# A GNN stack on one core: the dot product's plane scattered in two rounded parts, a fourth of the direction selections made in the first MLP

**Profile.** One profiled execution on the slowest core, in us unless ns is written; L12 is line 12 of the kernel. 1 busy time (PEld: TensorE's weight loads), 2 busy tenths in 40 slices (PEclk: granted clock), 3 DMA queues, 4 the chain that ended last, 5 costly groups with the idle time before them and its releaser, 6 DMA issues.

```text
span 164.8 us, 3325 instructions
## 1 busy us (share of the span) xinstructions
PE 158.6 (96%) x957; PEld 117.5 (71%) x957; DVE 127.6 (77%) x313; ACT 117.2 (71%) x312; POOL 103.1 (63%) x94
## 2 busy tenths in 40 slices
PE   6999999998999999899999999999999999999992
PEld 2267783744898998567567777777777787999751
DVE  1888959996396878657999999999999946646531
ACT  3475549847986768879779999999999961266101
POOL 3497292898997999497977677677677621000000
PEclk9999999999999999999999999999999999999999
DMA  5999999993998500000000670000000000000001
GB/s 135 319 398 370 419 427 427 421 383 67 421 347 313 227 2 0 0 4 0 0 2 2 199 314 0 0 0 0 0 0 4 0 0 0 4 0 0 4 0 64
DMA packets 5163, 21.73 MB, mean 132 GB/s; under 512 B 797, under 2 KB 1565, under 8 KB 3358
## 3 DMA queue, kind: packets, MB, share of 16 engines
q1 hardware_dynamic: 5054, 21.44, 34.2%
q10 hardware_dynamic: 96, 0.12, 0.3%
HBM read 21.30 MB, written 0.26 MB: 131 GB/s over the span
## 4 chain that ended last, share of the span: by engine, by line
PE 89%; POOL 3%; ACT 3%; DVE 1%; issue 1%; ACTq 0%
PE bank L1091 11%; PE bank L1052 9%; PE bank L937 8%; PE bank L977 5%; PE bank L1192 4%; PE bank L1106 4%; PE bank L1078 4%; PE bank L1082 4%; PE bank L1103 4%; PE bank L1093 4%; PE bank L917 3%; PE bank L955 2%; POOL ac_lo L412 2%; PE bank L1035 2%; PE bank L1037 2%; PE bank L945 2%
## 5 line engine op out<-in xcount | busy, mean ns | idle before, releaser
L412 POOL TENSOR_TENSOR ac_lo<-prod,ac_hi 128x512 fp32r<-128x512 f32 x31 | 39.9, 1288 | 14.1 <-ACT ac_hi L532 14.1
L502 ACT ACTIVATE ysel<-oh,cols 128x128 f32 (+1 forms) x96 | 31.2, 393 | 0.0
L1091 PE MATMUL bank<-ysel,prod 128*128 128x384 f32 x64 | 25.8, 485 | 0.0
L375 POOL TENSOR_SCALAR tpw<-tpw,cols 128x256 f32<-128x256 f32 x21 | 24.2, 1169 | 0.1
L532 ACT ACTIVATE ac_hi<-prod 128x512 fp32r<-128x512 f32 x31 | 19.4, 627 | 2.7 <-DVE prod L821 2.1
L344 POOL TENSOR_TENSOR rstd<-ve,neghalf 128x1 f32<-128x1 f32 x5 | 3.1, 614 | 28.2 <-DVE ve L616 28.2
L1093 PEld LDWEIGHTS bank<-oh,prod 128*128 128x128 f32 x64 | 12.1, 190 | 8.5
L438 ACT ACTIVATE tpw<-bank 128x512 f32<-128x512 f32 x29 | 15.5, 602 | 3.7 <-PE bank L937 3.5
L824 DVE TENSOR_TENSOR prod<-tdot,tpw 128x128 f32<-128x128 f32 x32 | 17.8, 555 | 0.0
L821 DVE TENSOR_TENSOR prod<-bank,tpw 128x384 f32<-128x384 f32 x32 | 17.3, 542 | 0.0
L1052 PEld LDWEIGHTS bank<-hT,w 128*128 128x128 f32 x128 | 15.3, 192 | 0.9 <-ACT hT L444 0.4
(11 more groups left out here) (182 smaller groups left out, 367.2 us busy)
## 6 DMA issues: line engine op xcount, KB each, us to landing
w<-in_w SPq DMA_DIRECT2D x8, 1024.0 KB, 20.6
l2w<-in_l2w SPq DMA_DIRECT2D x2, 2048.0 KB, 8.5
wqk<-in_wqk SPq DMA_DIRECT2D x2, 1024.0 KB, 6.9
src_i<-in_srow SPq DMA_DIRECT2D x2, 1024.0 KB, 6.3
wv<-in_wv SPq DMA_DIRECT2D x1, 1024.0 KB, 9.9
wout<-in_wout SPq DMA_DIRECT2D x1, 1024.0 KB, 13.6
brow<-in_brow SPq DMA_DIRECT2D x1, 512.0 KB, 10.7
xs<-in_x SPq DMA_DIRECT2D x1, 256.0 KB, 3.3
```

What stands on the lines that cost most here:

```text
L375: pool.tensor_scalar(tpw[:, c, 128:384], tpw[:, c, 128:384], cols[:, C_Y + 4 * c:C_Y + 4 * c + 1], None, ALU.mult).then_inc(y0_pool, 1)
L412: pool.tensor_tensor(ac_lo[b][:, :], prod[b][:, 1:5, :].rearrange("p q u -> p (q u)"), ac_hi[b][:, :], ALU.subtract).then_inc(ac_left, 1)
L502: last = act.activation(ysel[k][:, m, :], one, ACT.Copy, scale=y_of(c, m + 1))
L1091: pe.matmul(P[7][:, 0:384], p[:, 0, :], ysel[k][:, :, :].rearrange("p m n -> p (m n)"), start=first, stop=last, skip_group_check=True)
```

**Starting point.**

| what | before |
|---|---|
| time, median of 3 | 167.38 us (166.75 to 167.94) |
| the profiled execution's own time | 166.68 us |
| its span | 164.8 us |
| granted TensorE clock, mean | 0.999 |
| PE busy | 158.6 us (96%) |
| DVE busy | 127.6 us (77%) |
| ACT busy | 117.2 us (71%) |
| POOL busy | 103.1 us (63%) |
| share of TensorE in the chain that ended last | 89% |
| GpSimd's subtraction `ac_lo`, 128x512 | 31 of them, mean 1288 ns |
| ScalarE's rounding `ac_hi`, 128x512 | 31 of them, mean 627 ns |
| three steps of `ysel` in the loop, one after the other | 0.98 us |
| fp32r product of 256 columns in the second MLP, start to start | 0.12 us |

**Reference program.**

```python
# layer 0: masked attention with 8 heads, then the first MLP (512 -> 2048 -> 512)
xm = layer_norm(x + attn(x) @ w_out.T + b_out)
mlp = relu(xm @ w1.T + b1) @ w2.T + b2
# layer 1: messages over 4096 edges, 128 channels, a scalar and a vector part
x0, x1 = lin(x[:, :128], W_up0), lin(x[:, 128:], W_up1)     # x1: 128 channels x 3 directions
h = edge_attr_8
for W in (W_mlp1, W_mlp2, W_mlp3):                            # the radial MLP
    h = SILU_2MOM * silu(h @ W / sqrt(W.shape[0]))
w1, w2, w3, w4 = split(h @ W_mlp4 / 8, 4)
s0, s1, y0, y1 = x0[sender], x1[sender], edge_attr_4[:, :1], edge_attr_4[:, 1:4]
p1 = w1 * s0 * y0
p2 = (w2 * s0)[:, :, None] * y1[:, None, :]                   # the direction selections weigh this
p3 = w3[:, :, None] * s1 * y0[:, None, :]
p4 = w4 * einsum('eum,em->eu', s1, y1) / sqrt(3)              # the dot product
msg0, msg1 = segment_sum([p1, p4], receiver), segment_sum([p2, p3], receiver)
out = (msg0 @ W_out0, msg1 @ W_out1) / sqrt(256) / 10
# layer 2: GIN with a second MLP (512 -> 1024 -> 512)
out = relu(((1 + eps) * x + segment_sum(x[src], dst)) @ W1 + b1) @ W2 + b2 + x
```

**Patch.**

- D joins A and C: ScalarE rounds and GpSimd subtracts 640 columns in place of 512 (`split`), and one fp32r product of 256 columns scatters D's two parts side by side into a bank of its own. Rounding waits for all of a chunk's products. Only the last chunk's D is scattered in fp32. Two transposes behind the loop add D's two parts.
- The dot product's last sum is written to PSUM, not to SBUF.
- `ysel` of chunks 4, 8, ... 28 is made by VectorE in the first MLP, in one operation of 384 columns each. ScalarE makes the others.
- The two late scalings by y0 go from GpSimd to VectorE, between parts of its loop.
- The residual x is copied to the result banks by ScalarE, and `un` is added by VectorE; both were products of TensorE with the identity. The norms behind the loop are split between VectorE and ScalarE, and the output products are ordered anew.
- In the front, the radial MLP's pairs and a one-hot step stand in another order, with three warming products fewer. The second MLP's first weights are loaded late in the loop, to another place.

The diff without its context lines, declarations left out:

```diff
+EARLY = EC // UNROLL - 1
...
+        l2w1 = at("l2w1", o_tpw + 20 * chunk_bytes, [128, DB, F2], f32)
...
+        ysel_early = at("ysel_early", o_wv, [128, EARLY, 3, 128], f32)
...
-        xup_hi = at("xup_hi", o_w2, [128, D], f32r)
-        xup_lo = at("xup_lo", o_w2 + 2048, [128, D], f32r)
-        o = o_w2 + 4096
+        xup_hi = at("xup_hi", o, [128, D], f32r)
+        xup_lo = at("xup_lo", o + 2048, [128, D], f32r)
+        o += 4096
+        dmsg = at("dmsg", o, [128, 256], f32)
+        o += 1024
...
-        ac_hi = [at(f"ac_hi{i}", o + i * 2048, [128, 512], f32r) for i in range(UNROLL)]
-        o += UNROLL * 2048
-        ac_lo = [at(f"ac_lo{i}", o + i * 2048, [128, 512], f32r) for i in range(UNROLL)]
-        o += UNROLL * 2048
+        split = at("split", o, [128, UNROLL, 2, 640], f32r)
+        o += UNROLL * 5120
...
-            sp.wait_ge(proj_mm, 1)
-            sp.dma_start(l2w1[:, :, :], l2w1_d).then_inc(in_l2w1, 16)
...
+            sp.wait_ge(prod_ready, 28)
+            sp.dma_start(l2w1[:, :, :], l2w1_d).then_inc(in_l2w1, 16)
...
-                pool.tensor_tensor(ac_lo[b][:, :], prod[b][:, 1:5, :].rearrange("p q u -> p (q u)"), ac_hi[b][:, :],
+                pool.tensor_tensor(split[:, b, 1, :], prod[b][:, 1:6, :].rearrange("p q u -> p (q u)"), split[:, b, 0, :],
...
-                if c < len(y0_late):
-                    times_y0(y0_late[c])
...
-                act.wait_ge(ac_ready, c + 1)
-                act.activation(ac_hi[k][:, :], prod[k][:, 1:5, :].rearrange("p q u -> p (q u)"),
+                act.wait_ge(prod_ready, c + 1)
+                act.activation(split[:, k, 0, :], prod[k][:, 1:6, :].rearrange("p q u -> p (q u)"),
...
-            first_product(2, 2)
...
+            first_product(2, 2)
...
-                    weigh(i * UNROLL + k, k, False)
+                    if k:
+                        weigh(i * UNROLL + k, k, False)
...
+            act.wait_ge(prod_ready, EC)
+            act.activation(P[4][:, 0:256], xs[:, 0:256], ACT.Copy).then_inc(xs_laid, 1)
...
+            act.wait_ge(d_left, 1)
+            act.activation(P[5][:, 0:256], xs[:, 256:512], ACT.Copy).then_inc(xs_laid, 1)
...
-            act.activation(msgT[:, 7, :], P[7][:, 384:512], ACT.Copy, scale=3.0 ** -0.5).then_inc(msgT_act, 1)
...
+            act.wait_ge(dT_mm, 1)
+            act.activation(msgT[:, 7, :], P[1][:, 0:128], ACT.Copy, scale=3.0 ** -0.5).then_inc(msgT_act, 1)
...
+            def relu_half(n):
+                act.wait_ge(mean_ready, n)
+                act.activation(hn[:, 256:512], P[5][:, 0:256], ACT.Relu, bias=neg_mean[:, :]).then_inc(relu_act, 1)
+            relu_half(1)
...
-            act.activation(hT[:, 2:4, :], P[1][:, 0:256], ACT.Copy).then_inc(rst_ready, 1)
+            act.activation(hT[:, 2:4, :], P[1][:, 0:256], ACT.Copy).then_inc(rst_act, 1)
...
-            act.wait_ge(hT_ready, 4)
+            relu_half(2)
+            act.wait_ge(hT_ready, 5)
...
+            onehot(1, ohd, 0, 8)
...
-            for c in range(0, EC - POOL_OH, 8):
+            for c in range(8, EC - POOL_OH, 8):
...
+            dve.wait_ge(oh_ready, EC)
...
+                if j % 2 == 0 and j // 2 < EARLY:
+                    n = j // 2
+                    c = (n + 1) * UNROLL
+                    dve.tensor_tensor(ysel_early[:, n, :, :],
+                                      oh[:, c, :].bitcast(f32).unsqueeze(1).broadcast_to([128, 3, 128]),
+                                      cols[:, C_Y + 4 * c + 1:C_Y + 4 * c + 4].unsqueeze(2).broadcast_to([128, 3, 128]),
+                                      ALU.mult).then_inc(ysel_dve, 1)
...
-                dve.scalar_tensor_tensor(out=t[:, :], in0=g[:, 384:512], scalar=y_of(c, 3), in1=t[:, :],
+                whole = t[:, :] if first else P[4][:, k * 128:(k + 1) * 128]
+                dve.scalar_tensor_tensor(out=whole, in0=g[:, 384:512], scalar=y_of(c, 3), in1=t[:, :],
...
-                dve.tensor_tensor(p[:, 5, :], t[:, :], w[:, 3, :], ALU.mult).then_inc(prod_ready, 1)
+                dve.tensor_tensor(p[:, 5, :], whole, w[:, 3, :], ALU.mult).then_inc(prod_ready, 1)
...
-            dve.wait_ge(y0_pool, Y0_B + len(y0_by_pool) + len(y0_late))
-            with dve.Fori(1, EC // UNROLL) as i:
-                for k in range(UNROLL):
-                    messages(i * UNROLL + k, k, False)
+            dve.wait_ge(y0_pool, Y0_B + len(y0_by_pool))
+            for n, (lo, hi) in enumerate(((1, 4), (4, 7), (7, EC // UNROLL))):
+                with dve.Fori(lo, hi) as i:
+                    for k in range(UNROLL):
+                        messages(i * UNROLL + k, k, False)
+                if n < 2:
+                    times_y0(y0_late[n])
+                    dve.wait_ge(y0_in, len(y0_in_mlp) + len(y0_by_dve) + n + 1)
...
+            dve.wait_ge(scattered, EC - 1)
+            dve.tensor_copy(dmsg[:, :], P[5][:, 0:256]).then_inc(d_left, 1)
...
-            def relu_banks(made, relu_ready):
+            def relu_banks(made, order):
...
-                for g in range(2):
-                    dve.wait_ge(made, g + 1)
+                for n, g in enumerate(order):
+                    dve.wait_ge(made, n + 1)
...
-                stat(2)
-                for g in range(2):
-                    dve.tensor_scalar(hn[:, g * 256:g * 256 + 256], P[4 + g][:, 0:256], mv[:, 0:1], 0.0,
-                                      ALU.subtract, ALU.max).then_inc(relu_ready, 1)
+                link(dve.bn_aggr(mv[:, :], stats[:, 0:2, :].rearrange("p n s -> p (n s)")))
+                dve.tensor_scalar(neg_mean[:, :], mv[:, 0:1], -1.0, None, ALU.mult).then_inc(mean_ready, 1)
+                dve.tensor_scalar(ve[:, :], mv[:, 1:2], EPS, None, ALU.add).then_inc(var_ready, 1)
+                dve.tensor_scalar(hn[:, 0:256], P[4][:, 0:256], mv[:, 0:1], 0.0,
+                                  ALU.subtract, ALU.max).then_inc(relu_dve, 1)
...
-            relu_banks(l1_mm, relu2_ready)
+            relu_banks(l1_mm, (1, 0))
...
-            dve.wait_ge(relu2_ready, 2)
+            dve.wait_ge(relu_dve, 1)
+            dve.wait_ge(relu_act, 1)
...
-            dve.tensor_copy(hT[:, 0:2, :], P[0][:, 0:256].rearrange("p (b n) -> p b n", b=2)).then_inc(rst_ready, 1)
+            dve.tensor_copy(hT[:, 0:2, :], P[0][:, 0:256].rearrange("p (b n) -> p b n", b=2)).then_inc(rst_dve, 1)
+            dve.wait_ge(un_ready, 1)
+            for g in range(2):
+                dve.tensor_tensor(P[4 + g][:, 0:256], P[4 + g][:, 0:256], un[:, g * 256:g * 256 + 256],
+                                  ALU.add).then_inc(un_ready, 1)
...
-            relu_banks(down2_mm, relu3_ready)
+            relu_banks(down2_mm, (0, 1))
...
-            keep_clock(4, 3)
-            pe.wait_ge(in_wm, 16)
-            radial_pair(1, 0)
+            keep_clock(1, 3)
...
-            radial_pair(1, 1)
+            pe.wait_ge(in_wm, 16)
+            radial_pair(1, 0)
...
+                if b == 1:
+                    radial_pair(1, 1)
...
-                if b == 6:
+                if b == 5:
...
-                pe.wait_ge(ysel_ready, c + 1)
+                early = c >= UNROLL and k == 0
+                if early:
+                    pe.wait_ge(ysel_dve, c // UNROLL)
+                else:
+                    pe.wait_ge(ysel_ready, c + 1 if c < UNROLL else c + 1 - c // UNROLL)
+                y = ysel_early[:, c // UNROLL - 1, :, :] if early else ysel[k][:, :, :]
...
-                pe.matmul(P[7][:, 0:384], p[:, 0, :], ysel[k][:, :, :].rearrange("p m n -> p (m n)"),
-                          start=first, stop=last, skip_group_check=True)
-                d = pe.matmul(P[7][:, 384:512], p[:, 5, :], oh[:, c, :].bitcast(f32), start=False, stop=last,
-                              skip_group_check=True)
-                if last:
-                    d.then_inc(bd_done, 1)
+                b = pe.matmul(P[7][:, 0:384], p[:, 0, :], y.rearrange("p m n -> p (m n)"),
+                              start=first, stop=last, skip_group_check=True)
...
+                    b.then_inc(bd_done, 1)
+                    pe.matmul(P[1][:, 0:128], p[:, 5, :], oh[:, c, :].bitcast(f32), start=True, stop=False,
+                              skip_group_check=True)
...
-                pe.matmul(P[6][:, :], oh[:, c, :], ac_hi[k][:, :], start=first, stop=False,
+                pe.matmul(P[6][:, :], oh[:, c, :], split[:, k, 0, 0:512], start=first, stop=False,
...
-                pe.matmul(P[6][:, :], oh[:, c, :], ac_lo[k][:, :], start=False, stop=c == EC - 2,
-                          skip_group_check=True).then_inc(scattered, 1)
+                pe.matmul(P[6][:, :], oh[:, c, :], split[:, k, 1, 0:512], start=False, stop=c == EC - 2,
+                          skip_group_check=True)
+                pe.matmul(P[5][:, 0:256].rearrange("p (s u) -> p s u", s=2), oh[:, c, :], split[:, k, :, 512:640],
+                          start=first, stop=c == EC - 2, skip_group_check=True).then_inc(scattered, 1)
...
```

(77 more changed lines are left out.)

**Outcome.** New time over old: 1.0212, so slower.

The kernel after the change takes 170.94 us (median of 6, 170.60 to 171.34) against 167.26 us of before (median of 6 in the same comparison). The ratio is 1.0212, with a 95% interval of 1.0184 to 1.024: slower, and 4.4 us above the top of the predicted range. The profiled execution took 171.0 us, its span is 169.3 us. The granted TensorE clock is 1.0 in both profiles.

The account below looks back on a forecast made before the run. TensorE was taken to bound the edge loop. Loop -2.7, its start -0.6, early selections +0.4, front +0.45, behind the loop +0.3 - 0.7 - 0.2 sum to -3.05: from 167.4 to 164.4 us; predicted 164.5, range 162.8 to 166.5.

Parts of the forecast that it names:

- The late scalings' move: Edge loop: two GpSimd scalings of 0.96 us between its subtractions move to VectorE, with no cost there in the sum.
- The loop's start: First edge chunks: GpSimd loses two late scalings, but three subtractions of 1.6 us take most back; 0.6 us gained.
- The early selections: First MLP: seven selections on VectorE, one a pair of blocks, about 0.6 us each, fill it; 0.4 us charged.
- The loop's pace: Edge loop: a 0.12 us fp32r product replaces the 0.21 us plane; 1.70 us a chunk, about 2.7 us less over 28.
- The front: Before the first MLP: one radial pair moves from idle time in between the query products; 0.45 us lost.
- Behind the loop: After the edge loop: transposes and last product cost 0.3 us, residual product gives back 0.7, split final relu 0.2.
- The extra transposes: Behind the loop: the extra transposes together with the last product cost 0.3 us.
- the residual's move: Behind the loop: the moved residual product, 1.03 us, gives back 0.7 us.
- the final relu: Behind the loop: splitting the final relu gives back 0.2 us.
- The way to the other side: VectorE bounds first MLP (3 us lost), GpSimd's 1.8 us subtraction takes loop's gain: 169 us; slower by over 1%: 0.06.

**Why the prediction was wrong.**

The forecast was 164.5 us, and the kernel took 170.94 us, 2.1% slower than before (167.26 us).

**The main cause.** The change leaves or puts VectorE operations whose operands are all in SBUF beside GpSimd's subtractions, in places where other engines wait for them, and such an operation is held until the subtraction ends. With the two late scalings left out, the first four dot sums in PSUM and the seven early selections cut to one, the same kernel took 165.52 us, 5.4 us less than the change as it was made and 1.4% under the kernel before. Held operations account for the larger part: 2.4 us for the two late scalings and 2.2 us for the first four products of the dot sum, each by the kernel with that part alone changed. Six of the seven early selections account for 1.4 us.

**The late scalings' move, charged at nothing on VectorE.** This step failed. The prediction took the two scalings off GpSimd and did not price them where they went. There each was held to 1.61 us, let the engines behind it run dry, and the stretches with the two scalings lost 1.0 us and 1.2 us against the kernel that leaves them out, which took 168.55 us, 2.4 us less as a whole. With their result sent to PSUM they took 0.48 us and the kernel 168.38 us, as without them (0.7% and 0.6% over the kernel before). So it is the hold and not the work: VectorE has the time for the work itself.

**The loop's start, forecast as 0.6 us gained.** This step failed too, by 2.1 us: from the first gather to chunk 3's product with the rest of its rounded planes it took 13.17 us, 1.49 us more than before. The prediction had the right reason at hand, that the last product would no longer read two SBUF operands beside GpSimd. It missed that the first four chunks still do (`whole = t[:, :] if first`), and that the rounding now waits for that product where it had waited only for A and C. A hold that was off the path came onto it: 2.54 us a chunk. The hold itself stood in the profile of the kernel before, where 30 of 32 products ended 0.15 us behind a subtraction, at a mean of 0.56 us in place of 0.28. With the sum in PSUM for these chunks as well, this stretch took 11.08 us and not 13.17, which is the gain of 0.6 us that was forecast, and the kernel 168.73 us. The Trainium skill's page "SBUF — State Buffer", section "SBUF: two separate sides", says that VectorE and GpSimd share a pair of SBUF ports, which whichever starts first holds for its whole instruction; VectorE's operation is concerned when it has two SBUF inputs or runs in a two-port mode. The trace agrees: 1.30 us beside the subtraction and 0.28 us with one operand in PSUM. Beside GpSimd's one-hot selections it fits less well: there the splits, which read two SBUF operands, ended 0.33 us before the selection's recorded end. For the scaling, which reads a single tensor, the Trainium skill's page "VectorE: DVE Perf Modes", section "Why PSUM operands drop a tier", says that a PSUM operand rules out the mode that takes both ports; 0.48 us with the output in PSUM against 1.61 us agrees.

**The early selections, charged at 0.4 us.** The mechanism was right, the size was off: 1.46 us. VectorE did come to be full in the first MLP, 20.98 of the 22 us from 45 to 67 us. The selections took 0.61 us each, as estimated, but the splits beside them grew from a mean of 0.78 to 0.90 us: the last seven all ran beside GpSimd's one-hot selections and took 1.09 us each, against 0.68 us where nothing held them. The look-ahead hides the backlog while it grows, and the MLP's last blocks pay for it. With one selection in place of seven the kernel took 169.58 us. What seven give in the loop, where ScalarE then makes fewer, is 1.8 us, little more than they cost here.

**The loop's pace.** The mechanism was right, one fp32r product in place of the dot product's fp32 plane: 1.79 us a chunk fell to 1.68 us. Over the loop it was 2.2 us once nothing disturbs it; 2.7 us had been forecast, though the forecast's own 0.09 us a chunk over 28 chunks makes 2.5. Up to chunk 27 the loop gained 2.6 us, and the last three chunks gave 0.36 us back. ScalarE and GpSimd keep up only on the average: in a chunk that has a selection to make they need 1.76 us. With ScalarE making every selection the loop ran at 1.76 us from chunk 9 on, and the kernel took 166.26 us.

**The front.** The order of the radial products cost 0.16 us where 0.45 us was charged (0.15 to 0.39 us in the seven profiles of kernels with this front). The matmuls ahead of it took 1.06 us longer in the profile after; their code is the same, but one profile of the kernel before does not show that this is chance alone.

**Behind the loop.** From chunk 30's product with the rest of its rounded planes to the end 0.23 us were gained, where 0.6 us had been forecast. The extra transposes and the new order of the output products cost 0.47 us up to the second layer's first product, and the residual's move gave back 0.52 us there, not 0.7; the final relu gained its 0.2.

**The way to the other side** was named with one right half: VectorE did come to bound the first MLP. Its other half, a subtraction too long for the pace, came true only in the last chunks: at 1.57 us it let the loop run at 1.68 us, but without a gather beside it the last one took 1.75 us against 1.32 before, and TensorE waited 0.26 us in it for the subtraction.

**What to carry to other kernels.**

When an operation moves to another engine, price it beside what runs on the neighbour there: VectorE work with all operands in SBUF did not end before GpSimd's running subtraction had (0.28 us became 1.30, 0.56 became 1.61), and one operand or the output in PSUM ended that. A group's mean hides it: look for operations that always end a fixed time behind the neighbour's. When a wait is moved to a later producer, look whether that producer is sometimes held, and look at the loop's first iterations, which may take another branch than the steady ones. An engine that is 82% busy in a stage (VectorE, 17.9 us of 22 us in the first MLP before) has no room for another 4.3 us, even where the look-ahead hides the backlog at first.

**What the runs showed of the hardware.**

- VectorE's operation of 128x256 fp32, SBUF to SBUF, began 0.10 us behind a GpSimd subtraction of 1.57 us and ended at 108.86, 0.14 us after that subtraction. GpSimd itself was not slowed: it ran its next subtraction at once, 3.14 us for both.
- The same scaling with its result in PSUM took 0.48 us beside a running subtraction.
- Beside GpSimd's one-hot selections (128x512, int32 to fp32r, 1.7 us) not every operation of VectorE with all operands in SBUF grew. In the profile after, a remainder of 128x128 that began 0.1 us behind a selection's start took 0.28 us; the splits of 128x512 that began 0.28 us behind it took 1.09 us in place of 0.68 and ended 0.33 us before the selection's recorded end. Why the end differs from the subtractions' is open.
- The twelve warming matmuls of 512 columns at the program's start, the same in all eight profiles, took between 4.09 and 5.30 us: their starts lie 0.43 us apart at first and about 0.22 us after a step, as at 1.2 and at 2.4 GHz. The step came after seven starts in the kernel before and not within the twelve in the kernel after. The profile shows a granted clock of 1.0 throughout.
